# Placing rows of queries and keys by transfers on the chip in place of selection matmuls and copies, in a fused attention and mixture-of-experts kernel

**Trace summary.** How to read it: one execution, slowest core, us unless ns; L and a number is a source line. 1 busy time by engine, 2 the same in 40 slices (tenths; PEclk the granted TensorE clock), 3 DMA queues, 4 the chain that set the end, 5 groups by cost and what they waited for, 6 DMA issues and landing times.

```text
span 157.1 us, 3612 instructions
## 1 busy us (share of the span) xinstructions
PE 143.6 (91%) x1172; PEld 123.9 (79%) x1172; DVE 132.6 (84%) x500; ACT 113.2 (72%) x269; POOL 46.9 (30%) x47
## 2 busy tenths in 40 slices
PE   6989999999997999999999999999989999699810
PEld 5688887887795788988889889999779998499700
DVE  6979999787899989898988699899999449967794
ACT  3697888877986789856999896467965568377700
POOL 6543102000052040400520015993511993022011
PEclk9999999999999999999999999999999999999995
DMA  4999800000000000000000000000010000100202
GB/s 138 301 328 277 162 8 0 0 4 0 0 4 0 0 4 0 0 6 2 0 4 0 0 4 0 0 2 4 2 37 29 0 6 11 56 0 0 67 0 67
DMA packets 10624, 5.99 MB, mean 38 GB/s; under 512 B 752, under 2 KB 10608, under 8 KB 10608
## 3 DMA queue, kind: packets, MB, share of 16 engines
q1 hardware_dynamic: 10192, 5.58, 12.9%
q10 hardware_dynamic: 416, 0.21, 0.5%
HBM read 3.69 MB, written 1.05 MB: 30 GB/s over the span
## 4 chain that ended last, share of the span: by engine, by line
PE 77%; DVE 12%; ACT 6%; issue 3%; DVEq 0%; ACTq 0%
PE bank L625 16%; PE bank L502 8%; PE bank L479 5%; PE bank L519 5%; PE bank L366 5%; PE bank L363 5%; PE bank L367 4%; PE bank L368 4%; DVE X L1484 3%; PE bank L552 3%; PE bank L532 3%; PE bank L451 2%; PE bank L459 2%; PE bank L452 2%; PE bank L423 2%
## 5 line engine op out<-in xcount | busy, mean ns | idle before, releaser
L299 POOL TENSOR_TENSOR RS<-VE,nhalf 128x4 f32<-128x4 f32 x14 | 14.1, 1011 | 65.4 <-DVE VE L1261 65.4
L1484 DVE SCALAR_TENSOR_TENSOR X<-bank,CW,X 128x128 f32<-128x128 f32 x80 | 22.4, 342 | 8.1 <-PE bank L625 8.1
L625 PEld LDWEIGHTS bank<-w2n,Pr 128*128 128x128 f32 x192 | 24.9, 191 | 3.0 <-ACT Pr L1045 1.1
L625 PE MATMUL bank<-w2n,Pr 128*128 128x128 f32 x192 | 25.2, 275 | 0.6 <-ACT Pr L1045 0.6
L1356 DVE TENSOR_REDUCE negm<-bank 128x8 f32<-128x512 f32 x32 | 21.4, 683 | 3.0 <-PE bank L479 2.7
L1045 ACT ACTIVATE Pr<-bank 128x512 f32<-128x512 f32 x27 | 16.2, 605 | 8.4 <-PE bank L368 8.2
L980 ACT ACTIVATE Pr<-bank 128x512 f32<-128x512 f32 x32 | 18.7, 598 | 3.8 <-PE bank L502 3.4
L502 PE MATMUL bank<-Qs,Kb 128*128 128x128 f32 x128 | 18.8, 274 | 0.0
L502 PEld LDWEIGHTS bank<-Qs,Kb 128*128 128x128 f32 x128 | 16.8, 191 | 2.1 <-issue 1.2
L479 PE MATMUL bank<-Kb,Qs 96*128 96x256 f32 x64 | 14.2, 313 | 1.2 <-DVE negm L1356 0.8
L366 PE MATMUL bank<-XH,w1h 128*128 128x512 f32 x32 | 15.2, 475 | 0.0
(11 more groups left out here) (160 smaller groups left out, 343.0 us busy)
## 6 DMA issues: line engine op xcount, KB each, us to landing
X<-in_L_attn_x SPq DMA_DIRECT2D x4, 256.0 KB, 4.5
Kb<-kone SPq DMA_DIRECT2D x8, 128.0 KB, 4.2
XP<-in_x_snake SPq DMA_DIRECT2D x3, 256.0 KB, 4.1
out<-XN SPq DMA_DIRECT2D x3, 256.0 KB, 2.2
w1n<-in_L_ffn_w SPq DMA_DIRECT2D x1, 512.0 KB, 5.3
w2n<-in_L_ffn_w SPq DMA_DIRECT2D x1, 512.0 KB, 6.3
out<-XN SPq DMA_DIRECT2D x2, 128.0 KB, 1.8
wqkv_n<-in_L_attn_w_qkv SPq DMA_DIRECT2D x1, 192.0 KB, 3.1
```

The lines of the kernel that those rows point to most:

```text
L625: i = mm(ps[output_bank(n, s)][:, s * P:(s + 1) * P], lhs[:, s * P:(s + 1) * P], w, start=True, stop=True)
L1484: V.scalar_tensor_tensor(out=acc[:, b, t], in0=ps[output_bank(n)][:, t * P:(t + 1) * P], scalar=CW[:, b, t, k:k + 1], in1=acc[:, b, t], op ...
```

**Starting point.**

| | us |
|---|---|
| median of 3 runs | 159.04 (159.0 to 159.65) |
| the profiled execution | 159.18 |
| its span | 157.1 |
| PE busy | 143.6 (91%) |
| DVE busy | 132.6 (84%) |
| ACT busy | 113.2 (72%) |
| POOL busy | 46.9 (30%) |
| PE in the chain that ended last | 77% |

**Reference program.**

```
x = x + layernorm(attention(layernorm(x)))
x = x + layernorm(moe(layernorm(x)))

attention: 16 heads of 8 features, rows taken in a snake order, 4 segments of 128 rows;
           within a segment each query sees every second row (64 keys);
           softmax, weighted values, output projection
moe:       router softmax over 8 experts, the two largest kept with their probabilities,
           silu(x W1) W2 for the experts, plus a shared gated expert scaled by a sigmoid
```

**Patch.**

- Batches 1 to 3: `select_k`, `select_q`, `k_rows` and `q_rows` are gone. SP issues `k_place(b)` (three DMAs of 128 KB) and `q_place(b)` (three DMAs of 256 KB), each copying a whole tile (`kch`, `kcl`, `qch` or `qcl`, 128 partitions) into 32 partitions of `Ks` or `Qs`. For this the host permutes the rows of the query and key weights, so that feature c of group g lies on partition 4c + g, and `sel` (batch 0) reads the identity with that stride.
- Those who used the copies' semaphores now wait for the transfers (`k_in[b]`, `q_in[b]`): `k_blocks`, `scores_q`, and `q_high`, `k_high`, `q_low`, `k_low` of the next batch, which overwrite the sources. `x_T`, `project`, `values` and the first hidden matmul wait for `kl` or `ql`, which have now read the PSUM bank.
- `add_rows` moves from DVE (four instructions) to POOL (two, 128x512 each).
- SP's list: ones for slot 0, `k_place(1)`, `q_place(1)`, load of W1, ones for slot 1, load of the output weights, `k_place(2)`, `q_place(2)`, loads of X, W2 and down weights, `k_place(3)`, `q_place(3)`, stores.
- Two warm-up matmuls before `select_q(1, 3)` are gone, and the lists of PE, ACT, DVE and POOL are in new orders up to the end of batch 0's MoE. The loop over batches 1 to 3 is the same but for `add_rows`.

```diff
+            def q_place(b):
+                if b >= 2:
+                    sp.wait_ge(S["s2"], 8 * (b - 1))
+                for j in range(PARTS):
+                    sp.wait_ge(S["ql" if j == 2 else "qh"], b + 2)
+                    sp.dma_start(Qs[32 * j:32 * j + 32, b % 2].bitcast(F32),
+                                 (qcl if j == 2 else qch)[:].bitcast(F32)).then_inc(q_in[b], 16)
+            def k_place(b):
+                sp.wait_ge(S["kb_d"], HG * (b + 1))
+                for j in (0, 2, 1):
+                    sp.wait_ge(S["kl" if j == 1 else "kh"], b + 2)
+                    sp.dma_start(Ks[32 * j:32 * j + 32].bitcast(F32),
+                                 (kcl if j == 1 else kch)[:].bitcast(F32)).then_inc(k_in[b], 16)
...
+            key_ones(0)
+            k_place(1)
+            q_place(1)
             sp.dma_start(w1n[:], w1.rearrange("e d f -> d e f")).then_inc(S["ld_w1"], 16)
+            key_ones(1)
+            sp.dma_start(woT[:], w_outT).then_inc(S["ld_wout"], 16)
+            k_place(2)
+            q_place(2)
+            for b in range(B):
+                sp.dma_start(X[:, b], x_v[b]).then_inc(ld_x[b], 16)
             sp.dma_start(w2n[:], w2.rearrange("e f d -> f e d")).then_inc(S["ld_w2"], 16)
             sp.dma_start(dwn[:], down).then_inc(S["ld_dwn"], 16)
...
+            k_place(3)
+            q_place(3)
...
+            def add_rows(b):
+                pool.wait_ge(pw[1], b + 1)
+                pool.wait_ge(S["xn"], NT * (b + 1))
+                nc.gpsimd.tensor_tensor(TR[:, b], Y[:], RS[:, 1, b].unsqueeze(2).to_broadcast([P, NT, D]),
+                                        ALU.mult).then_inc(S["yr"], 1)
+                pool.wait_ge(S["yr"], b + 1)
+                pool.wait_ge(ld_x[b], 16)
+                nc.gpsimd.tensor_tensor(TR[:, b], TR[:, b], X[:, b], ALU.add).then_inc(S["tr"], NT)
...
 (POOL)      powers(1, 0)
+            key_columns(3)
+            add_rows(0)
+            router_low()
+            powers(2, 0)
+            shared_low()
+            powers(1, 1)
+            add_rows(1)
             experts_low()
-            powers(2, 0)
-            router_low()
-            key_columns(3)
-            powers(1, 1)
-            shared_low()
             powers(2, 1)
             powers(1, 2)
+            add_rows(2)
             powers(2, 2)
+            router_exp(2)
             add_weighted(0)
-            router_exp(2)
             powers(1, 3)
+            add_rows(3)
...
 (PE)        scores_k(0, 3, (1,)), attend(0, 2), scores_q(1, 3), attend(0, 3), values(2),
             attend_T(0, 2), attend_T(0, 3), max_T(1), output_T(0), scores_k(1, 0, (0,)),
             project(0), scores_k(1, 0, (1,)), scores_k(1, 1, (0,)), x_T(3),
             scores_k(1, 1, (1,)), scores_q(2, 0), ...
...
 (k_blocks)
-                dve.wait_ge(S["ks"], 2 * b + 2)
+                dve.wait_ge(k_in[b], 16 * PARTS)
 (scores_q)
-                        pe.wait_ge(S["qs_a"], 3 * b + 4)
-                        pe.wait_ge(S["qs_d"], b)
+                        pe.wait_ge(q_in[b], 16 * PARTS)
```

More of the change, by code:

```diff
@@ L34 @@
 KH = KB // 2
+PARTS = 3
 SNAKE = 23
@@ L690, in _ @@
             scores_q(0, 3, (1,))
[L691 to L694, removed]
+            values(1)
             max_T(0)
-            values(1)
+            q_project(2)
             k_project(2)
             scores_k(0, 0)
-            q_project(2)
-            scores_q(1, 0, (0,))
             scores_k(0, 1, (0,))
-            scores_q(1, 0, (1,))
+            attend(0, 0)
             scores_k(0, 1, (1,))
-            attend(0, 0)
+            scores_q(1, 0)
@@ L732, in _ @@
-            attend(1, 0)
[L733 to L739, removed]
+            scores_k(1, 0, (1,))
+            scores_k(1, 1, (0,))
+            x_T(3)
+            scores_k(1, 1, (1,))
+            scores_q(2, 0)
+            q_project(3)
+            scores_q(2, 1, (0,))
+            k_project(3)
+            scores_q(2, 1, (1,))
@@ L765, in _ @@
             project(1)
-            scores_k(2, 1)
+            scores_k(2, 1, (0,))
+            attend(2, 0)
+            scores_k(2, 1, (1,))
             scores_q(3, 0, (0,))
-            attend(2, 0)
+            moe_in(0)
             scores_q(3, 0, (1,))
-            scores_k(2, 2, (0,))
-            values(3)
+            scores_k(2, 2)
             scores_q(3, 1)
-            moe_in(0)
+            attend_T(2, 0)
+            router(0)
+            scores_q(3, 2, (0,))
             attend(2, 1)
-            scores_k(2, 2, (1,))
@@ L776, in _ @@
-            scores_q(3, 2, (0,))
-            attend_T(2, 0)
+            scores_k(2, 3)
+            attend_T(2, 1)
+            attend(2, 2)
+            gate(0)
             scores_q(3, 2, (1,))
-            scores_k(2, 3, (0,))
-            attend(2, 2)
-            scores_k(2, 3, (1,))
-            scores_q(3, 3, (0,))
-            attend_T(2, 1)
-            router(0)
-            scores_q(3, 3, (1,))
             attend(2, 3)
             attend_T(2, 2)
-            gate(0)
             attend_T(2, 3)
-            max_T(3)
@@ L791, in _ @@
             up(0)
+            scores_q(3, 3)
             output_T(2)
             expert_h(0, 0)
+            project(2)
+            max_T(3)
+            moe_in(1)
+            expert_h(0, 1)
             scores_k(3, 0, (0,))
-            project(2)
+            shared_o(0)
             scores_k(3, 0, (1,))
-            expert_h(0, 1)
+            expert_h(0, 2)
             attend(3, 0)
             scores_k(3, 1, (0,))
-            shared_o(0)
+            expert_h(0, 3)
             attend_T(3, 0)
-            expert_o(0, 0)
@@ new lines, in _ @@
+            v_blocks(0)
+            normalise_x(3, (0,))
+            v_blocks(1)
+            normalise_x(3, (1,))
+            max_rows(0)
+            k_high(2)
+            router_high()
+            exps(0, 0)
+            normalise_x(3, (2,))
+            exps(0, 1, (0,))
+            attended(0, 0)
+            normalise_x(3, (3,))
+            exps(0, 1, (1,))
+            exps(0, 2, (0,))
+            q_high(2)
+            exps(0, 2, (1,))
+            attended(0, 1)
+            exps(0, 3)
@@ L1156, in _ @@
+            attended(0, 2)
+            attended(0, 3)
+            experts_high()
+            max_rows(1)
+            o_copy(0)
+            v_blocks(2)
+            exps(1, 0, (0,))
+            y_copy(0)
+            exps(1, 0, (1,))
+            x_copy(3)
+            exps(1, 1)
+            q_high(3)
+            k_high(3)
+            attended(1, 0)
+            exps(1, 2, (0,))
+            shared_high()
             attended(1, 1)
             exps(1, 2, (1,))
-            exps(1, 3, (0,))
@@ L1622, in _ @@
-            maxima(2, 2, (1,))
-            k_low(3)
-            maxima(2, 3, (0,))
-            q_low(3)
-            maxima(2, 3, (1,))
-            divide(1, 0)
-            gather(2, 0)
-            max_split(2)
-            k_blocks(3, (0,))
-            divide(1, 1)
-            neg_mean(2, 0)
-            max_rows(2)
-            k_blocks(3, (1, 2, 3))
-            q_rows(3)
+            q_low(3)
+            maxima(2, 1, (1,))
+            k_low(3)
+            maxima(2, 2)
+            spread_r(0)
@@ L1636, in _ @@
+            gather(2, 0)
+            maxima(2, 3, (0,))
+            divide(1, 0)
+            maxima(2, 3, (1,))
+            neg_mean(2, 0)
+            max_split(2)
+            divide(1, 1)
+            k_blocks(3, (0,))
+            max_rows(2)
+            k_blocks(3, (1, 2))
+            neg_mean(1, 0)
+            k_blocks(3, (3,))
             spread_y(1)
+            gather(1, 1)
             maxima(3, 0)
-            gather(1, 1)
+            x3_low(0)
             maxima(3, 1)
-            x3_low(0)
@@ L1641, in _ @@
-            neg_mean(1, 1)
-            maxima(3, 2)
-            add_rows(1)
+            logits(0)
+            maxima(3, 2, (0,))
+            spread_r(1)
+            gather(2, 1)
             divide(2, 0)
-            maxima(3, 3, (0,))
-            logits(0)
-            maxima(3, 3, (1,))
-            max_split(3)
+            maxima(3, 2, (1,))
+            silu_0(-1)
+            neg_mean(2, 1)
             divide(2, 1)
-            silu_0(-1)
-            max_rows(3)
+            maxima(3, 3)
@@ L1652, in _ @@
             largest_logit(0)
             below_largest(0)
+            max_split(3)
             gated(0)
[L1655 to L1656 removed]
+            router_sums(0)
             spread_y(2)
             gather(1, 2)
+            max_rows(3)
             silu_0(0)
[L1660 removed]
+            router_inverse(0)
+            probabilities(0)
             silu_0(1)
[L1662 to L1664 removed]
+            x3_low(1)
```

389 lines of the change are left out of this document (140 added, 249 removed), and 4 rows, old and new, of the table names.

**Predicted.** Up to 99.98 us PE's own work was taken as the bound, DVE close behind. Savings of 1.5, 0.9, 3.6 and 0.3 us less 0.3 lost total 6.0, from the median of 159.04 to 153.0 us; range 149.5 to 157.5.

**Outcome.** Change in run time: -3.7%.

| | before | after |
|---|---|---|
| median, us | 159.02 (158.74 to 159.65, 4 runs) | 153.27 (153.22 to 159.61, 4 runs) |
| profiled execution, us | 159.18 | 153.29 |
| its span, us | 157.1 | 151.5 |

The ratio is 0.9632 with an interval of 0.9597 to 0.9668, faster by 5.75 us; 153.0 was predicted, with a range of 149.5 to 157.5. The run of 159.61 had a mean granted clock of 0.946 where its neighbours had 0.984 to 0.986, and is left out of the ratio, as two runs (163.1 and 164.6 us, clock 0.951 and 0.941) of the experiment with one more transfer are left out of its result.

The account below looks back on a forecast made before the run.

Parts of the forecast that it names:

- (a): From the start to the first `max_T` at 23.95 us: 1.5 us saved, bounds 0.7 and 3.7.
- (b): First to second `max_T`, 23.95 to 37.38 us: PE sheds 8 key selections, 0.9 us saved.
- (c): Second to third `max_T`, 37.38 to 56.32 us: 15.3 instead of 18.94 us, 3.6 saved, bounds 2 and 4.6.
- (d): Third `max_T` to `project(3)`, 56.32 to 99.98 us: 0.3 us saved, bounds minus 1.5 and 1.0.
- (e): Behind `project(3)`, after 99.98 us: 0.3 us lost on POOL's longer residual path, bounds 0 and 1.5.
- the time of the transfers: Key and query copies into 32 partitions: 4 and 6 us to the last landing, hidden in all batches, added wait 0.
- two of my own signs of being right: Expected in the new trace: queries of batches 2 and 3 land within 7 us; DMA windows show about 200 GB/s.
- Rival D: Queries land late, PE stops at `scores_q(2, 0)` and `(3, 0)`: gain gone at 10.2 us landing, up to 163.8 us; chance 0.07.
- Rival B: Ahead of 99.98 us, POOL's new instructions hold DVE: 3.4 us of the gain go, 156.4 us; chance 0.10.
- Rival C: PE stands at each `max_T` and `attend`: 12 attention segments at 0.3 us, 3.6 us back, 156.6 us; chance 0.11.
- Rival E: Whole kernel within the noise, Rival B and Rival C together: 159 us; chance 0.04.
- Rival A: Whole kernel: all 9.4 us of PE time shed is kept and the 0.8 us gap goes, 149.0 us; chance 0.10.

Follow-up runs that it names:

- the loads out of the way: Kernel after, with the loads of W1, slot 1's ones and the output weights issued ahead of `k_place(1)`: 153.18 us, ratio 0.9634.
- the experiment on the kernel before: Kernel before, with the low part of W1 on POOL moved three steps later, behind `powers(1, 1)` and `shared_low()`: 159.58 us, ratio 1.0045.

**Why the prediction was right, and where it was luck.**

The mechanism was the one predicted: PE is dense, sheds what it selected, and gets most of it back as time in the stretch in which DVE was as full as PE. By its own steps:

- (a) To the first `max_T`: 1.5 predicted, 1.29 measured. The two parts that I named for it, 0.66 and 0.5, make only 1.2; the 0.3 more had no row. DVE's list was indeed the longer one: PE waits 0.84 us for `Mq` there. And PE had less to shed than my 3.7 us: the new list brings `values(1)` ahead of this `max_T`. The groups of `values` up to the first `max_T`, before and after:

```profile
L459 PE MATMUL bank<-wqkv_n,xk 128*128 128x128 f32 x8 | 1.1, 275 | 0.0
...
L483 PE MATMUL bank<-wqkv_n,xk 128*128 128x128 f32 x16 | 2.1, 274 | 0.0
```

- (b) 0.9 predicted, 0.04 measured. PE did shed the eight key selections, but its busy time fell only from 13.43 to 12.80, and 0.59 us of gaps came in: 0.33 for `exps` on ACT and 0.26 for the queries of batch 1, whose cost I had put at nothing. Without the wait for the queries (the loads out of the way) the total did not change, so that term is below what the runs can tell. Why the matmuls there shrank by 0.63 and not 0.95 stays open.
- (c) 3.6 predicted, 4.09 measured; 14.3 of PE's busy time predicted, 14.14 measured, with 0.71 of gaps for my 1.0. That the busy times agree is luck in part: `values(2)`, eight matmuls or about 0.9 us, also leaves this stretch, for (b), whose own `values` went to (a), and my 14.3 had not counted that. What the runs add is the split, which I had not made: `add_rows` on POOL is 0.97 of it, the rest transfers and orders. The long `neg_mean` was counted as 2.2 us of DVE, and is worth about 0.9 us by the experiment on the kernel before.
- (d) 0.3 predicted, -0.10 measured.
- (e) 0.3 lost predicted, 0.28 gained measured. I had counted only the latency of POOL's two instructions. Within the new kernel the rows on POOL are a gain here: with them on DVE this part is 0.94 us longer, since `add_rows(3)` is then in the chain and `NM` meets POOL's addition at 105.77. In the kernel before that was not so: its two `NM` of this batch took 0.15 and 0.16 us (at 105.81 and 109.65), and its chain runs over PE alone from 99.98 to 112. Why this part is 0.28 us shorter than there stays open.

The step that failed is the time of the transfers, and two of my own signs of being right did not come (a landing within 7 us, about 200 GB/s), though the sum did not show it since a second size was off the other way. I took 205 GB/s from the ones and 6 us to the last landing of the queries. The rate is 129 to 132 GB/s; the last one lands 8.4 us after the first issue in batch 2 (first issue 32.71, last 33.95, landed at 41.15) and about 6.6 behind an issue at 49.26, or 7.8 in all, in batch 3. The cover was counted as 7.2 and 7.3 us; from first issue to `scores_q` it is 8.5 (41.23 - 32.71) and 8.2 (56.19 - 48.02), since the pieces of PE's list that I summed leave out the gaps and the slower pitches between them. So the margin is 0.1 and 0.3 us, not 1.2. Rival D had the right reason (source rows on 128 partitions, which no row showed) and the right place; its 10.2 us to lose the gain was not reached. One more copy reached it (first issue 33.03, last landing near 43.5, 10.5 us): 158.4 to 159.0 us, nearly no gain left. That the price fits is luck: the rival took 3 us a batch of waiting, and the run shows 1.88 and 1.59, with the clock behind them for most of the rest.

Rival B, POOL holding DVE: no instruction of DVE beside the new `add_rows` is lengthened by 0.5 us; the most is one `NM` of 0.46 us at 101.15, and most of the others there are maxima and have an input from PSUM. The one beside the low part of W1 lost 0.67. The first of POOL's two takes 1.04 us, not the 1.28 that I gave it:

```profile
43.26 1.04 POOL L321 TENSOR_TENSOR TR<-Y,RS 128x512 f32<-128x512 f32 x1
44.43 1.28 POOL L325 TENSOR_TENSOR TR<-TR,X 128x512 f32<-128x512 f32 x1
```

Rival C, gaps of 3.6 us in the segments of attention: 0.59 + 0.71 + 0.25 + 0.22 = 1.8 us from the first `max_T` to `project(3)`. The sum had 1.0 for (c) and 0.7 for (d), where 0.71 and 0.47 came, and nothing for the 0.59 of (b). Rival E's 159 us was mis-added: B and C together, 3.4 and 3.6 us, make 160.0. Rival A, all of PE's 9.4 us: PE's busy time fell by 6.7. The missing 2.7 us are spread over all stretches: counted with the `values` where they now stand, PE sheds about 1.0 less than the sum had in (a), 0.3 in (b), 0.7 in (c) and 0.6 in (d). Part of it may be drawn time of matmuls that no neighbour follows closely any more; this is not shown. The two warm-up calls, 0.86 us of the 9.4, were not tested by themselves.

The Trainium skill (SBUF — State Buffer, "Door 1: The DMA port swizzle") says that 32 partitions reach 8 of 16 ports, and gives some 218 GB/s as the limit for them. By that rule the trace agrees for 32 to 32 partitions (199 to 205 GB/s); the 129 GB/s of 128 to 32 are below it, and there the measurement decides.

**What to carry to other kernels.**

- A row that shows "an SBUF copy into 32 partitions" is not the row of this copy if its source has another shape: one run of the form by itself (four forms, one kernel) would have replaced the widest bound of this prediction by a number.
- Moving work to another engine is worth what the waiting order allows: the same `add_rows` on POOL was +1.7 us in the old order and -2.3 us in the new one, and transfers and rows together, with the old lists of PE, ACT and DVE, were 10 us slower than the kernel before. Ask for each moved result how many instructions stand between its start and its first reader.
- A hidden transfer with 0.1 to 0.3 us to spare is not hidden safely: 256 KB more cost 5 us, more than the waits it made, as TensorE's clock fell behind a gap. When a change opens a gap in PE, read the granted clock behind it too: with the old orders it was up to a third of the loss (5.1 of 15.9 us).

**What the runs showed of the hardware that I had not expected.**

- A DMA from 128 partitions into 32 moves 129 to 132 GB/s with the 16 engines full, one from 32 into 32 moves 199 to 205, one from 128 into 128 at least 288, one from 32 into 128 some 186.
- Issuing one such copy from SP takes 0.60 us whether it has 128 or 256 KB; six in a row are 3.8 us of the queue and stand in the chain (16.85 to 20.69).
- A gap of PE of 1.88 us, ended at 43.5, was followed by a granted clock of 0.89 over 14 us; one of 1.59 us, ended at 61.9 in the same run, by none. One of 1.41 us in the kernel before with the rows on POOL was followed by 0.80 and 0.77 over 8 us, one of 2.35 us with the old orders by 0.54 and 0.60 over 8 us. With gaps of up to 5.7 us, eight slices of 4.3 us ahead of the last are below 9, five of them at the lower level. In the kernel after, the gaps ahead of `project(3)`, 0.84 us at most, were followed by no such slice.
